# TensorE's group loop in a Fourier layer: fewer groups written out before and behind it

## What was changed

TensorE's loop now runs from group 1 through group n - 1. In front of it stand only the pixels of group 0 and `spectrum(1)`, behind it only `forward(n - 1)`. So that the same waits hold in every pass, two semaphore counts start one higher: VectorE adds one to `sp_ready`, and it clears the sum of moments with a memset that adds one to `gm_ready`, after which every group's moments are added. The last pass also runs `spectrum(n)`, on data that nobody reads; VectorE adds one to `yt_ready` to release it.

```diff
--- before.py
+++ after.py
@@ -855,7 +855,7 @@
         @block.gpsimd
         def _(pool):
             for i in range(n):
-                pool.wait_ge(s.sp_ready, i + 1)
+                pool.wait_ge(s.sp_ready, i + 2)
                 for j in range(2):
                     for k in range(2):
                         nc.gpsimd.tensor_copy(view[64 * k:64 * k + 64, :, j, :, G * i:G * i + G],
@@ -926,11 +926,8 @@
             def gram_sum(i):
                 moments, total = ps[:, 1, 0, 0:C], K["gacc"][:, :]
                 dve.wait_ge(s.gm_done, i + 1)
-                if i == 0:
-                    ve.tensor_copy(total, moments).then_inc(s.gm_ready, 1)
-                else:
-                    dve.wait_ge(s.gm_ready, i)
-                    ve.tensor_tensor(total, total, moments, ALU.add).then_inc(s.gm_ready, 1)
+                dve.wait_ge(s.gm_ready, i + 1)
+                ve.tensor_tensor(total, total, moments, ALU.add).then_inc(s.gm_ready, 1)
 
             mix_vector(nc, dve, s, K, M, first, raw)
             dve.wait_ge(s.ev_a, NB)
@@ -940,6 +937,8 @@
             dve.wait_ge(s.ms_done, 2 * NB)
             dve.wait_ge(s.par_in, 16 * 12)
             norm_vector(nc, dve, s, K, G * n, first, scale_bias, n_w, n_t, n_s, n_1, ps[:, 0, 0])
+            ve.memset(K["gacc"][:, :], 0.0).then_inc(s.gm_ready, 1)
+            dve.sem_inc(s.sp_ready, 1)
             inverse_turn(0)
             spectrum_turn(1)
             for i in range(n + 1):
@@ -958,6 +957,8 @@
                     pixels_turn(i, 1, 1)
                 if i + 2 < n:
                     spectrum_turn(i + 2)
+                elif i + 2 == n:
+                    dve.sem_inc(s.yt_ready, 1)
 
         @block.tensor
         def _(pe):
@@ -967,10 +968,10 @@
                 e = half
                 pe.wait_ge(u_in[half], 16 * loads * i + 16 * (loads + before))
                 if half == 0:
-                    at_least(pe, s.sp_ready, i - 1)
+                    at_least(pe, s.sp_ready, i)
                 else:
                     pe.wait_ge(s.t_ready, 2 * i + 2)
-                    at_least(pe, s.gm_ready, i - 1)
+                    at_least(pe, s.gm_ready, i)
                 pe.nop(nofuse=True)
                 for a in range(4):
                     for g in range(G):
@@ -985,7 +986,7 @@
             def spectrum(i):
                 pe.wait_ge(s.yt_ready, i + 1)
                 if not (isinstance(i, int) and i == 0):
-                    at_least(pe, s.gm_ready, i - 1)
+                    pe.wait_ge(s.gm_ready, i)
                     pe.wait_ge(s.uo_ready, 4 * i)
                 for half in range(2):
                     pe.nop(nofuse=True)
@@ -996,7 +997,7 @@
                 if more:
                     pe.wait_ge(s.uo_ready, 4 * i + 6)
                 else:
-                    pe.wait_ge(s.sp_ready, i)
+                    pe.wait_ge(s.sp_ready, i + 1)
                 pe.nop(nofuse=True)
                 transform_y(nc, K, ps[:, 0], vt).then_inc(s.fy_done, 1)
 
@@ -1004,7 +1005,7 @@
                 if more:
                     pe.wait_ge(s.uo_ready, 4 * i + 7)
                 else:
-                    pe.wait_ge(s.gm_ready, i)
+                    pe.wait_ge(s.gm_ready, i + 1)
                 pe.nop(nofuse=True)
                 gram_product(nc, ps[:, 1, 0, 0:C], vt).then_inc(s.gm_done, 1)
 
@@ -1026,20 +1027,14 @@
             if not first:
                 pe.wait_ge(s.w_in, 64)
             pe.wait_ge(s.t_ready, 1)
-            for i in range(2):
-                pixels(i, 0)
-                pixels(i, 1)
-                if i >= 1:
-                    forward(i - 1, True)
-                spectrum(i + 1)
-            with pe.Fori(2, n - 1) as i:
+            pixels(0, 0)
+            pixels(0, 1)
+            spectrum(1)
+            with pe.Fori(1, n) as i:
                 pixels(i, 0)
                 pixels(i, 1)
                 forward(i - 1, True)
                 spectrum(i + 1)
-            pixels(n - 1, 0)
-            pixels(n - 1, 1)
-            forward(n - 2, True)
             forward(n - 1, False)
```

## The program it belongs to

```python
v = transpose(concat([x, gx, gy]) @ p_w + p_b)          # (128, 32, 64, 64)
for i in range(4):
    x_ft = rfft2(v)                                     # 12 x 12 modes of each sign kept
    x1 = irfft2(modes(einsum('bixy,ioxy->boxy', x_ft, W1), einsum(..., W2)))
    x2 = einsum('bcxy,cd->bdxy', v, w_w[i]) + w_b[i]
    v = x1 + x2
    v = (v - mean(v)) * rsqrt(var(v) + eps) * bn_g[i] + bn_b[i]
    if i < 3: v = relu(v)
```

## The kernel as it stood

| | before |
|---|---|
| median of 3 runs | 3128.35 us (3124.46 to 3130.44) |
| profiled execution, its own time | 3122.08 us |
| its span in the profile | 3120.3 us |
| mean granted TensorE clock | 0.875 of full speed |
| TensorE matmuls busy | 2438.1 us, 78% |
| VectorE busy | 2019.6 us, 65% |
| ScalarE busy | 991.4 us, 32% |
| GpSimd busy | 650.1 us, 21% |

### Its profile

How to read it: one execution, slowest core, us unless ns; L and a number is a source line. 1 busy time by engine, 2 the same in 40 slices (tenths; PEclk the granted TensorE clock), 3 DMA queues, 4 the chain that set the end, 5 groups by cost and what they waited for, 6 DMA issues and landing times. The chain is left out here.

```text
span 3120.3 us, 189954 instructions
## 1 busy us (share of the span) xinstructions
PE 2438.1 (78%) x87568; PEld 1509.5 (48%) x87568; DVE 2019.6 (65%) x3193; ACT 991.4 (32%) x1530; POOL 650.1 (21%) x806
## 2 busy tenths in 40 slices
PE   2468999967799997769999875824488783699999
PEld 1235666634466664436666531201266662344444
DVE  4447888846588886648888750025467666467776
ACT  1532333314133332413333240001001110367776
POOL 3002443210145421004541100000135540000000
PEclk8778999978899998879999987966777775899999
DMA  6045666643699996269999836962122210578886
GB/s 177 12 99 133 164 158 158 160 111 115 213 313 308 317 310 189 81 209 304 315 315 313 255 130 250 430 159 64 43 64 67 65 41 10 105 131 142 142 142 110
DMA packets 254087, 532.11 MB, mean 171 GB/s; under 512 B 80376, under 2 KB 127096, under 8 KB 232440
## 3 DMA queue, kind: packets, MB, share of 16 engines
q1 hardware_dynamic: 134152, 320.76, 37.0%
q10 hardware_dynamic: 119728, 208.46, 23.3%
HBM read 314.35 MB, written 214.78 MB: 170 GB/s over the span
## 5 line engine op out<-in xcount | busy, mean ns | idle before, releaser
L880 ACT ACTIVATE p_v<-p_ps,k_scale_bias 128x1024 f32<-128x1024 f32 x384 | 441.5, 1200 | 962.5 <-PE p_ps L738 931.7
L861 POOL COPY k_xm<-p_sp 64x288 f32<-64x288 f32 x384 | 268.4, 699 | 1268.9 <-DVE p_sp L304 1252.1
L294 DVE STREAM_TRANSPOSE p_vt<-p_v 128x1024 f32<-128x1024 f32 x384 | 451.3, 1214 | 9.0 <-ACT p_v L880 9.0
L738 PEld LDWEIGHTS p_ps<-k_idfty,p_t 32*64 32x64 f32 x24576 | 295.6, 137 | 193.6 <-issue 193.6
L2098 DVE TENSOR_TENSOR x_ht<-x_ht,x_mask 128x384 f32<-128x384 f32 x512 | 262.1, 555 | 142.2 <-ACT x_ht L2069 95.6
L299 DVE STREAM_TRANSPOSE p_at<-p_ps 128x1024 f32<-128x1024 f32 x192 | 228.5, 1228 | 185.0 <-PE p_ps L272 185.0
L2069 ACT ACTIVATE x_ht<-x_ph,w_b 128x384 f32<-128x384 f32 x576 | 302.8, 577 | 135.8 <-PE x_ph L2121 135.8
L738 PE MATMUL p_ps<-k_idfty,p_t 32*64 32x64 f32 x24576 | 325.0, 239 | 20.8 <-issue 20.7
L747 PEld LDWEIGHTS p_ps<-p_vt 128*32 128x32 f32 x24576 | 223.3, 110 | 154.6 <-issue 154.6
L747 PE MATMUL p_ps<-p_vt 128*32 128x32 f32 x24576 | 236.2, 200 | 68.6 <-issue 68.6
L272 PE MATMUL p_ps<-p_vt,k_dfty 32*32 32x512 f32 x6144 | 241.6, 629 | 23.0 <-DVE p_vt L294 13.8
(11 more groups left out here) (306 smaller groups left out, 2954.8 us busy)
## 6 DMA issues: line engine op xcount, KB each, us to landing
field<-p_v ACTq DMA_DIRECT2D x768, 256.0 KB, 4.4
p_v<-field SPq DMA_DIRECT2D x128, 1024.0 KB
x_mask<-expert_weights SPq DMA_DIRECT2D x32, 1536.0 KB, 14.7
l_v<-field SPq DMA_DIRECT2D x16, 2048.0 KB, 25.8
k_xm<-field SPq DMA_DIRECT2D x12, 2048.0 KB, 25.0
k_mixw<-in_L_tok_fw_dram SPq DMA_DIRECT2D x16, 1152.0 KB, 10.9
at_cf<-state_coefficients SPq DMA_DIRECT2D x32, 384.0 KB
k_mixw<-field SPq DMA_DIRECT2D x4, 2048.0 KB, 24.2
```

Source lines behind the costliest of these rows:

```text
L294: return nc.vector.transpose(cols(vt), cols(px.rearrange("p (g m) -> p g m", g=G)))
L738: ins = nc.tensor.matmul(ps[64 * a1:64 * a1 + 64, g, col:col + S], lines, K["idfty"][rows, :], start=False, stop=True, skip_group_check=True)
L861: nc.gpsimd.tensor_copy(view[64 * k:64 * k + 64, :, j, :, G * i:G * i + G], sp[64 * j:64 * j + 64, :, :, 16 * k:16 * k + M1].rearrange("p ...
L880: nc.scalar.activation(field[:, 2 * q:2 * q + 2, CH * half:CH * half + CH], ps[:, e, 2 * q:2 * q + 2, :], ACT.Relu, bias=bias, scale=scale ...
```

## Expected

TensorE was taken to set the pace while its code is resident, with first passes slowed by arriving instructions. Savings of 26.8 us a layer, 80.4 for three, less 5 given back: 3128.35 - 80.4 + 5 = 3053 us, 8 in 10 between 3038 and 3069.

## On the chip

The edit saved 2.4% of the run time.

The changed kernel took 3048.84 us (median of 4 runs, 3046.87 to 3049.01) against 3126.78 us before (now 4 runs, 3124.46 to 3130.44): 77.9 us less. The ratio is 0.976 with a 95% interval of 0.9745 to 0.9776. The profiled execution took 3049.01 us, with a span of 3047.2 us, 73.1 us under the span before.

What follows compares the result with a forecast made beforehand.

Steps and rivals of the forecast that it cites:

- Group 2 costs a repeated pass where it cost a first one, 17.0 us saved a layer.: Front of TensorE's pixel loop, three Fourier layers before the last: group 2 takes 13.4 us instead of 30.4, saving 17.0.
- 9.8 us a layer saved at the back.: Layer's end: pixels of group n - 1 and forward products of n - 2 take 11.9 us instead of 21.7.
- The surplus inverse products cost nothing.: One extra 1.5 us set a layer falls into TensorE's 4.6 us wait for pixel transposes, so nothing counted.
- Leaving the loop ahead of the last products costs nothing.: Fetching code for the last forward products moves to the loop exit; that stretch already stalls, so nothing counted.
- Give back 5 us for weight loads that now fall into quick passes.: Early groups, layers 1 and 2: DMA over 90% busy, a 1.15 MB weight load takes 3.7 us; 5 us in all.
- The rival: Loop code at another address no longer kept: 90 repeated passes cost 17.0 us more each, about 4,580 us; given little chance.

## Looking back

### Why the prediction was right

The main cause of the measured 77.9 us is that TensorE runs two pass bodies less per layer for the first time. A pass body that TensorE runs for the first time took 25 to 41 us in the six kernels measured, and a repeated one 13.4 us, for the same matmuls. (The last body before, which has no inverse products, took 21 to 24 us where a repeated one takes 11.9 for the same part.) It was shown apart from everything else by cutting the changed loop in two in the middle of each layer, where no buffer fills or drains: the first pass of the second copy took 25.2, 27.7 and 28.8 us between passes of 13.4, and the kernel took 3094.73 us instead of 3048.84. During that pass in layer 0 six 16 KB packets came over the DMA queue of TensorE's instructions, and none in the 13 passes behind it. Over the whole program that queue carried 145 packets (2.38 MB) before and 111 (1.82 MB) after. Six bodies at six packets would be 36 and not 34, but the last body of each layer had no inverse products. Three variants that each had one such body more per layer than the changed kernel all carried 129, six more a layer.

Part of what a new body costs is waiting for "issue", and the rest is a lower clock. In layer 0 that first pass of the second copy waited 6.5 us for "issue", and its matmuls were busy for 18.7 us instead of 13.0, at a granted clock of 0.73 instead of 1.00, a mean over stretches at TensorE's two levels (1.2 and 2.4 GHz): about half each. The clock stood at 0.50 from the end of the first wait, at 438.9 us, and again from 451.0 us, 1 us behind the end of the second. In the first pass of the changed kernel's loop in layer 0, waits of 14.6 us were two thirds of the 21.6 us over a repeated pass. The Trainium skill says, on its page "Runtime: NRT & Kernel Launch", section "Instruction fetch mechanics", that TensorE's instruction memory holds 128 KiB and is refilled in 16 KiB blocks. Packets of that size, and a body of six of them whose later passes fetch nothing, agree with it. The same section of the Trainium skill holds that fetching is mostly hidden and that kernels prefer full unrolling where possible; here it is the other way round, as each body that ran for the first time took 9 to 27 us more than a repeated one, and the measurement decides.

Point by point:

- "Group 2 costs a repeated pass where it cost a first one, 17.0 us saved a layer." It fell from 28.7, 30.4 and 30.3 us to 13.4, 13.4 and 14.0: 48.6 us in three layers, 51 forecast. With one more first-time body put back at the front alone the kernel took 3094.92 us.
- "9.8 us a layer saved at the back." The pixels of the last group with the products of the one before took 12.5, 9.8 and 8.8 us less, and the last products 3.7 us less, 0.8 more and 0.5 more, so 33.5 us where 29.4 were forecast. Only layer 1's rows had been counted, for all three; layer 0's written-out pass was slower, 24.4 us instead of 21.7. With the last pass alone written out again the kernel took 3094.19 us.
- "The surplus inverse products cost nothing." Right: TensorE's wait for the pixel transposes behind them shrank from 4.6 to 3.1 us in all three layers.
- "Leaving the loop ahead of the last products costs nothing." About right: that stretch changed by 3.7 us less, 0.8 more and 0.5 more, as just named.
- "Give back 5 us for weight loads that now fall into quick passes." The weight loads were the right culprit, but the term is undersized. Group 3's pass grew by 5.0, 1.7 and 3.0 us, 9.7 in all, and the way was another: not the input came late, but ScalarE, which issues the stores of group 2 itself. With weight loads in flight that issue takes 10 to 12 us instead of 7 to 8; in the slow pass before, the next eviction came 20.7 us after the last and the issue was hidden, in a quick one the next eviction (ScalarE's reading of PSUM, on which the products along y wait) comes late by it. It hit layer 0 hardest, which reads little, and not the layers that the forecast had in mind. Moving the weight loads 8 groups later freed group 3's pass in every layer, but the total became 3062.31 us: groups 8 to 11 then took 41.8 us over repeated passes in the three layers, while group 3's pass and the first pass gave 29.8.
- Not foreseen: the one remaining first pass grew by 0.3, 1.2 and 2.2 us, and the group ahead of it by up to 1.1. The first pass is not only a matter of instructions: with the weight loads 8 groups later it took 26.3, 31.4 and 32.9 us instead of 35.0, 37.0 and 38.6.

Net, the forecast's terms gave 75.4 us; the three layers' group stretches gave 68.5. The remaining 9.4 us of the 77.9 are not explained. Of these, 4.6 lie outside the changed loops in the profiles: what is outside the three stretches took 1611.5 us before and 1606.9 after, and 1616.6, 1608.7, 1608.4 and 1611.6 with the four other variants, without a pattern. The other 4.8 are between medians and profiled executions, as the profiled execution before was 4.7 us faster than its median, and no run shows where they lie. The two passes do not add up singly either: put back one at a time they cost 45 and 46 us, 91 together, where the whole change gave 77.9. So the forecast of 3053 us came within 4 us partly because a front that gave less (33 us where 46 were forecast) was offset by a back that gave more, and by some 9 us that the change was not forecast to move. That part is luck; the price of a first-time body and what folding it in saves are not.

The rival was that the loop's code would no longer be kept between passes, at 17.0 us for each of 90 repeated passes. It did not come: repeated passes stayed at 13.4 us.

### What to carry to other kernels

Read the first pass of a long loop body against a later one: where the first has waits for "issue" and a lower clock, each written-out copy pays that again, and groups written out at either end of a loop are worth folding in even for a little surplus work. Start semaphore counts one higher, or release a last surplus stage, so that one body serves all groups. Then look at which slow pass had been hiding transfers: here 9.7 us came back through an engine that issues its own stores.

### What the runs showed of the hardware

- An instruction fetch of 98 KB spread over the pass costs far more than its share of the DMA engines: it took 1.4% of them in the 26 us around the new pass, while that pass was 11.8 us longer.
- A first pass is slower with bulk weight loads beside it: 35.0 us with them and 26.3 without in layer 0, for the same code; its longest wait for "issue" fell from 6.56 to 3.65 us.
- Issuing eight stores of 256 KB held ScalarE for 7.2 us without weight loads in flight and 11.7 with them (layer 0, groups 3 and 2 of the changed kernel).
